# First attention: two query tiles normalised at once, and an output projection in f32

### What is the reference?

```python
qkv = layernorm(x) @ w_qkv.T
q, k, v = to_heads(qkv)                    # 16 heads x 64
q = q * cos + rotate_half(q) * sin + fenc  # the same for k
attn = softmax(q @ k.T * 64 ** -0.5)       # 512 x 512 for each sequence and head
out = (attn @ v).transpose(0, 2, 1, 3).reshape(b, n, 1024)
x = x + out @ w_out.T + b_out
x = x + ffn(layernorm(x))
x = x + chunked_attention(layernorm(x))
x = x + ffn(layernorm(x))
```

### What was edited?

The product with the values writes two query tiles into the four quarters of its PSUM bank, so the reciprocal and the multiply take four heads' columns at once, two times a step rather than four. The turned output is copied to SBUF in f32 by ScalarE and not split, and the output weights stay in f32 and unscaled: each token tile of the output projection is one f32 matmul rather than three f16 ones, and the final addition has no scaling. The split of the output weights in the preparation goes.

```diff
@@ -153,7 +153,6 @@
         w_raw = s.sb("w_raw", [P, 5 * A_INNER], F32)
-        wo_raw = s.sb("wo_raw", [P, A_PAIRS, DIM], F32)
         fourier = s.sb("fourier", [2 * FREQS, SEQ], F32)
...
@@ -191,7 +190,7 @@
         w_hi, w_lo = (wa[k][:].rearrange("p a c -> p (a c)") for k in ("w_hi", "w_lo"))
-        to_split = [(wo_raw, wa["wo_hi"], wa["wo_lo"])] + [(t, wb[f"{k}_hi"], wb[f"{k}_lo"]) for k, t in raw_b.items()]
+        to_split = [(t, wb[f"{k}_hi"], wb[f"{k}_lo"]) for k, t in raw_b.items()]
         LATER = 16 * (6 + len(raw_b) + len(tables_b))
...
@@ -204,7 +203,7 @@
                 sp.dma_start(wa["sin"][:, half, :], d["sin"][half]).then_inc(tables_in, 16)
-            for to, name in ((wo_raw, "wo_a"), (w1_raw, "w1"), (w1t_raw, "w1t"), (w2t_raw, "w2t"), (wf["b1"], "b1"),
+            for to, name in ((wa["wo"], "wo_a"), (w1_raw, "w1"), (w1t_raw, "w1t"), (w2t_raw, "w2t"), (wf["b1"], "b1"),
                              (wf["b2"], "b2")):
...
@@ -340,10 +339,9 @@
         pt_lo = s.sb("pt_lo", [P, 2, HQ, TPB, P], F16)
-        inv_sum = s.sb("inv_sum", [P, 2, HQ], F32)
+        inv_sum = s.sb("inv_sum", [P, 2 * HQ], F32)
         heads_out = s.sb("heads_out", [P, 2, TPB, P], F32)
-        ot_hi = s.sb("ot_hi", [P, SEQ], F16)
-        ot_lo = s.sb("ot_lo", [P, SEQ], F16)
+        ot = s.sb("ot", [P, SEQ], F32)
         scores = s.ps("scores", [P, 2, HQ, SEQ])
...
@@ -368,8 +366,7 @@
         v_split = s.sem("v_split")
-        ot_hi_ready = s.sem("ot_hi_ready")
-        ot_split = s.sem("ot_split")
+        ot_copied = s.sem("ot_copied")
         ones_set = s.sem("ones_set")
...
@@ -481,32 +478,32 @@
                     pe.wait_ge(v_split, g + 1)
-                at_least(pe, pv_taken, 4 * g + u)
+                if u % 2 == 0:
+                    at_least(pe, pv_taken, 2 * g + u // 2)
                 for h in range(HQ):
+                    to = pv[:, HQ * (u % 2) + h, :]
                     pe.wait_ge(pt_split[h], 4 * g + u + 1)
                     for j in range(TPB):
                         p_hi = pt_hi[:, u % 2, h, j, :]
                         p_lo = pt_lo[:, u % 2, h, j, :]
-                        pe.matmul(pv[:, h, 0:HEADCOLS], p_hi, v_hi[:, par, j, h, :], start=(j == 0), stop=False)
-                        pe.matmul(pv[:, h, 0:A_HEAD], p_hi, v_lo[:, par, j, h, :], start=False, stop=False)
-                        done = pe.matmul(pv[:, h, 0:HEADCOLS], p_lo, v_hi[:, par, j, h, :], start=False,
+                        pe.matmul(to[:, 0:HEADCOLS], p_hi, v_hi[:, par, j, h, :], start=(j == 0), stop=False)
+                        pe.matmul(to[:, 0:A_HEAD], p_hi, v_lo[:, par, j, h, :], start=False, stop=False)
+                        done = pe.matmul(to[:, 0:HEADCOLS], p_lo, v_hi[:, par, j, h, :], start=False,
                                          stop=(j == TPB - 1))
                 done.then_inc(pv_ready, 1)
 
             def turn_out(p, par):
-                pe.wait_ge(pv_taken, 4 * p + 4)
+                pe.wait_ge(pv_taken, 2 * p + 2)
                 for t in range(TPB):
                     done = pe.transpose(side[:, t * P:(t + 1) * P], heads_out[:, par, t, :], ident[:])
                 done.then_inc(side_ready, 1)
 
             def project_out(p):
-                pe.wait_ge(ot_split, p + 1)
-                pair = bass.ds(p % A_PAIRS, 1)
-                o_hi = wo_hi[:, pair, :].rearrange("p a c -> p (a c)")
-                o_lo = wo_lo[:, pair, :].rearrange("p a c -> p (a c)")
+                pe.wait_ge(ot_copied, p + 1)
+                pair = wo[:, bass.ds(p % A_PAIRS, 1), :].rearrange("p a c -> p (a c)")
                 for t in range(TPB):
                     tok = slice(t * P, (t + 1) * P)
-                    done = three_products(pe, side[:, tok], ot_hi[:, tok], ot_lo[:, tok], o_hi, o_lo)
+                    done = pe.matmul(side[:, tok], ot[:, tok], pair, start=True, stop=True)
                 done.then_inc(side_ready, 1)
...
@@ -617,9 +614,9 @@
 
-            def out_hi(p, count):
+            def copy_out(p, count):
                 act.wait_ge(side_ready, count + 1)
-                act.activation(ot_hi[:], side[:], ACT.Copy).then_inc(ot_hi_ready, 1)
+                act.activation(ot[:], side[:], ACT.Copy).then_inc(ot_copied, 1)
 
...
@@ -628,7 +625,7 @@
                     if u == 3 and not is_first(g):
-                        out_hi(g - 1, side_count(g, "ot"))
+                        copy_out(g - 1, side_count(g, "ot"))
                     probs_hi(g, u)
...
@@ -693,13 +690,13 @@
 
-            def normalise(g, par, u):
-                dve.wait_ge(pv_ready, 4 * g + u + 1)
-                dve.reciprocal(inv_sum[:, u % 2, :], pv[:, 0:HQ, A_HEAD]).then_inc(inv_ready, 1)
-                dve.wait_ge(inv_ready, 4 * g + u + 1)
-                dve.tensor_tensor(heads_out[:, par, u, :].rearrange("p (h c) -> p h c", h=HQ),
-                                  pv[:, 0:HQ, 0:A_HEAD],
-                                  inv_sum[:, u % 2, :].unsqueeze(2).to_broadcast([P, HQ, A_HEAD]),
+            def normalise(g, par, half):
+
+                dve.wait_ge(pv_ready, 4 * g + 2 * half + 2)
+                dve.reciprocal(inv_sum[:], pv[:, :, A_HEAD]).then_inc(inv_ready, 1)
+                dve.wait_ge(inv_ready, 2 * g + half + 1)
+                dve.tensor_tensor(heads_out[:, par, 2 * half:2 * half + 2, :].rearrange("p u (h c) -> p (u h) c", h=HQ),
+                                  pv[:, :, 0:A_HEAD], inv_sum[:].unsqueeze(2).to_broadcast([P, 2 * HQ, A_HEAD]),
                                   ALU.mult).then_inc(pv_taken, 1)
...
@@ -707,22 +704,11 @@
 
-            def out_lo(p):
-                dve.wait_ge(ot_hi_ready, p + 1)
-                dve.tensor_tensor(ot_lo[:], side[:], ot_hi[:], ALU.subtract).then_inc(ot_split, 1)
-
             def add_out(p, count, before):
                 dve.wait_ge(side_ready, count + 1)
                 dve.wait_ge(side_taken, before)
                 x4 = x_all[:, bass.ds(p // A_PAIRS * TPB, TPB), :].rearrange("p t c -> p (t c)")
-                dve.scalar_tensor_tensor(out=x4, in0=side[:], scalar=1.0 / WSCALE, in1=x4, op0=ALU.mult,
-                                         op1=ALU.add).then_inc(side_taken, 1)
-
-            def before_normalise(g, par, u):
-                if u > 0:
-                    normalise(g, par, u - 1)
-                elif not is_first(g):
-                    normalise(g - 1, 1 - par, 3)
+                dve.tensor_tensor(x4, side[:], x4, ALU.add).then_inc(side_taken, 1)
 
...
@@ -734,17 +720,15 @@
                     after_maxima(g, which)
-                    before_normalise(g, par, which)
+                    if which == 0 and not is_first(g):
+                        normalise(g - 1, 1 - par, 1)
                 probs_lo(g, 2)
                 after_maxima(g, 2)
-                before_normalise(g, par, 2)
-                if not is_first(g):
-                    out_lo(g - 1)
+                normalise(g, par, 0)
                 probs_lo(g, 3)
                 if not is_first(g):
                     add_out(g - 1, side_count(g, "op"), taken_count(g, "end"))
                 after_maxima(g, 3)
-                before_normalise(g, par, 3)
 
...
@@ -757,8 +741,7 @@
             def tail():
-                normalise(LAST, LAST % 2, 3)
-                out_lo(LAST)
+                normalise(LAST, LAST % 2, 1)
                 add_out(LAST, side_count(STEPS, "op"), taken_count(STEPS, "end"))
...
@@ -1654,7 +1637,7 @@
                   "w_hi": a.sb("w_hi", [P, 5, A_INNER], F16), "w_lo": a.sb("w_lo", [P, 5, A_INNER], F16),
-                  "wo_hi": a.sb("wo_hi", [P, A_PAIRS, DIM], F16), "wo_lo": a.sb("wo_lo", [P, A_PAIRS, DIM], F16),
+                  "wo": a.sb("wo", [P, A_PAIRS, DIM], F32),
                   "cos": a.sb("cos", [P, 2, SEQ], F32), "sin": a.sb("sin", [P, 2, SEQ], F32),
...
```

More of the change, by code:

```diff
@@ L321, in attention_a @@
 def attention_a(nc, x_all, ident, wa):
-    xt_hi, xt_lo, w_hi, w_lo, wo_hi, wo_lo, cos, sin, four = (
-        wa[k] for k in ("xt_hi", "xt_lo", "w_hi", "w_lo", "wo_hi", "wo_lo", "cos", "sin", "four"))
+    xt_hi, xt_lo, w_hi, w_lo, wo, cos, sin, four = (
+        wa[k] for k in ("xt_hi", "xt_lo", "w_hi", "w_lo", "wo", "cos", "sin", "four"))
     STEPS = BATCH * A_PAIRS
@@ L652, in ahead @@
                 exps(0, 0)
-            run(act, ahead, step, lambda: out_hi(LAST, side_count(STEPS, "ot")))
+            run(act, ahead, step, lambda: copy_out(LAST, side_count(STEPS, "ot")))
         @block.gpsimd
```

### Where does the old version spend its time?

How to read it: one execution, slowest core, us unless ns; L and a number is a source line. 1 busy time by engine, 2 the same in 40 slices (tenths; PEclk the granted TensorE clock), 3 DMA queues, 4 the chain that set the end, 5 groups by cost and what they waited for, 6 DMA issues and landing times. The chain is left out here.

```text
span 1631.4 us, 45744 instructions
## 1 busy us (share of the span) xinstructions
PE 1335.9 (82%) x16074; PEld 916.2 (56%) x16074; DVE 1400.1 (86%) x2660; ACT 1161.1 (71%) x2306; POOL 972.2 (60%) x804
## 2 busy tenths in 40 slices
PE   1389999999999999999999999956477777767655
PEld 0156666666666666666666666634244555545533
DVE  6678889889899899899899899979689878898688
ACT  2278888888888888888888888835267766677544
POOL 4367677677677677677677677347544423344066
PEclk9999999999999999999999999978578867788778
DMA  5000000000000000000000000000000000000001
GB/s 206 0 1 1 0 0 0 0 0 0 0 0 0 0 0 0 0 0 0 0 0 0 0 0 0 2 1 1 0 1 1 2 2 1 1 2 1 2 14 39
DMA packets 5424, 11.35 MB, mean 7 GB/s; under 512 B 1392, under 2 KB 2640, under 8 KB 5104
## 3 DMA queue, kind: packets, MB, share of 16 engines
q1 hardware_dynamic: 5072, 8.38, 1.4%
q10 hardware_dynamic: 288, 2.10, 0.4%
HBM read 8.38 MB, written 2.10 MB: 6 GB/s over the span
## 5 line engine op out<-in xcount | busy, mean ns | idle before, releaser
L596 ACT ACTIVATE ah_pt_hi<-ah_pt 128x512 f16<-128x512 f32 x512 | 279.1, 601 | 81.1 <-PE ah_pt L478 81.1
L693 DVE TENSOR_TENSOR ah_pt_lo<-ah_pt,ah_pt_hi 128x512 f16<-128x512 f32 x512 | 327.7, 681 | 9.8 <-ACT ah_pt_hi L596 9.7
L589 ACT ACTIVATE ah_probs<-ah_scores,ah_neg_max 128x512 f32<-128x512 f32 x512 | 326.5, 701 | 0.9 <-DVE ah_neg_max L687 0.7
L687 DVE TENSOR_REDUCE ah_neg_max<-ah_scores 128x2 f32<-128x1024 f32 x256 | 311.1, 1216 | 0.0
L478 PE MATMUL ah_pt<-m_ident,ah_probs 128*128 128x128 f32 x2048 | 273.4, 276 | 2.6 <-ACT ah_probs L589 2.6
L437 POOL TENSOR_TENSOR ah_rot_lo<-ah_cos_part,ah_rot_hi 128x512 f16<-128x512 f32 x126 | 145.4, 1154 | 150.2 <-ACT ah_rot_hi L606 150.2
L478 PEld LDWEIGHTS ah_pt<-m_ident,ah_probs 128*128 128x128 f32 x2048 | 223.7, 141 | 4.2 <-ACT ah_probs L589 3.1
L425 POOL TENSOR_TENSOR ah_sin_part<-ah_sin_part,aw_sin 128x512 f32<-128x512 f32 x126 | 160.0, 1270 | 109.8 <-ACT ah_sin_part L601 109.8
L490 PE MATMUL ah_pv<-ah_v_hi,ah_pt_hi 128*128 128x65 f16 x2048 | 212.5, 194 | 1.8 <-DVE ah_heads_out L700 1.5
L490 PEld LDWEIGHTS ah_pv<-ah_v_hi,ah_pt_hi 128*128 128x128 f16 x2048 | 186.8, 97 | 45.7 <-issue 28.3
L491 PE MATMUL ah_pv<-ah_v_lo,ah_pt_hi 128*128 128x64 f16 x2048 | 211.9, 192 | 0.0
(11 more groups left out here) (230 smaller groups left out, 3656.7 us busy)
## 6 DMA issues: line engine op xcount, KB each, us to landing
p_w_raw<-in_w_a SPq DMA_DIRECT2D x1, 2560.0 KB, 12.9
out_x<-m_x_all SPq DMA_DIRECT2D x8, 256.0 KB, 2.0
m_x_all<-in_x ACTq DMA_DIRECT2D x1, 1792.0 KB, 8.8
aw_cos<-in_cos SPq DMA_DIRECT2D x2, 256.0 KB, 12.8
aw_sin<-in_sin SPq DMA_DIRECT2D x2, 256.0 KB, 13.1
p_wo_raw<-in_wo_a SPq DMA_DIRECT2D x1, 512.0 KB, 13.9
m_x_all<-in_x ACTq DMA_DIRECT2D x1, 256.0 KB, 4.0
p_w_raw<-in_w SPq DMA_DIRECT2D x1, 256.0 KB, 14.1
```

The lines of the kernel that those rows point to most:

```text
L589: act.activation(probs[:, u % 2, t, :], scores[:, u % 2, t, :], ACT.Exp, bias=neg_max[:, u % 2, t:t + 1]).then_inc(exp_ready, 1)
L596: act.activation(pt_hi[:, u % 2, h, :, :], pt[:, h, :, :], ACT.Copy).then_inc(pt_hi_ready[h], 1)
L687: dve.tensor_reduce(neg_max[:, u % 2, :], scores[:, u % 2, :, :], AX.X, ALU.max, negate=True).then_inc(max_ready, 1)
L693: dve.tensor_tensor(pt_lo[:, u % 2, h, :, :], pt[:, h, :, :], pt_hi[:, u % 2, h, :, :], ALU.subtract).then_inc(pt_split[h], 1)
```

### What were the times without the change?

| | before |
|---|---|
| time, median of 3 | 1633.41 us (1629.74 to 1633.61) |
| profiled execution | 1633.2 us, span 1631.4 us |
| TensorE busy | 1335.9 us, 82% |
| VectorE busy | 1400.1 us, 86% |
| ScalarE busy | 1161.1 us, 71% |
| GpSimd busy | 972.2 us, 60% |
| mean granted TensorE clock | 0.919 |

### What happened to the run time?

Change in run time: -0.34%.

The changed kernel takes 1626.71 us (median of 8 runs, 1624.16 to 1628.61), the kernel before, in the same series, 1630.90 us (8 runs): a ratio of 0.9966, 95% interval 0.9956 to 0.9977. That is a third of a per cent, 4 us, where 55 us were forecast. The profiled execution took 1627.85 us, with a span of 1626.0 us.

What follows compares the result with a forecast made beforehand. The prediction held no engine saturated in the first attention's 64-step loop: they hand work round, VectorE with short waits. 64 x 0.85 is 54 us, plus some 1 us of preparation; 1633.4 - 55 gives 1578 us, range 1545 to 1612.

Steps and rivals of the forecast that it cites:

- What bounds the loop: First attention's loop: no engine saturated, VectorE busy 89%, TensorE 96% with modelled ends, ScalarE 82%; they hand work round.
- of up to 1.67 us I expect half, about 0.85 us a step, to reach the end: Loop step: of VectorE's 1.32 us work and up to 0.35 us wait spared, half arrives; the rest turns into waits.
- TensorE's extra work: Output projection in the loop: four f32 matmuls cost 1.04 us against 0.66 us for twelve f16 ones, 0.4 us more.
- The way to the other side: f32 matmuls cost 0.26 us a record, 1.4 us more TensorE per step; it bounds, near 1645 us; chance of slower 0.05.
- VectorE's saving as such: Loop step: low half's 691 ns goes, four reciprocal-multiply pairs become two, saving 0.63 us; together 1.32 us busy.
- The preparation: Before the first attention: one split of the output weights goes, some 1 us less.

### Why was the prediction wrong?

The main cause: TensorE sets the step in the first attention, not VectorE. The change spared VectorE 65.7 us of busy time and gave TensorE 0.3 us of work more in each of 64 steps. In the loop the first brought 23.0 us and the second cost 18.7 us; the shorter preparation brought 1.2 us, and the span fell by 5.4 us. With all of VectorE's saving and TensorE's old work the kernel took 1608.03 us; the changed kernel, which differs from that in the f32 projection, took 1626.71 us.

- **What bounds the loop: wrong.** The prediction read the busy shares, TensorE 96% and VectorE 89%, noted that the ends of the first are modelled, and concluded that no engine was saturated. Matmuls added to the changed kernel (each f32 one of the output projection run twice, 0.90 us a step) lengthened the loop by 57.6 us, all of them; matmuls taken away (0.77 us a step) shortened it by 42.1 us, 87%. A VectorE instruction of 1.63 us put into every step lengthened it by 5.5 us, 5% of it. The bound was the engine with the 96%.
- **The step that failed: "of up to 1.67 us I expect half, about 0.85 us a step, to reach the end".** 1.67 us is what VectorE is spared in a step, work and wait. With TensorE's work kept as it was, 0.37 us a step arrived, 22%. The half was a guess; no row stood behind it. What could have bounded it were TensorE's own gaps that end on VectorE. The sine projection, which waits until VectorE has taken the cosine projection out of the shared bank, started 0.63 us behind the last score matmul in one step and 1.08 in the next, and starts 0.59 us behind it after the change: 0.26 us a step. A gap ahead of the output projection gave 0.14 us. One that grew where the loop jumps back took 0.12 us of that again, and 0.05 us came from the first matmuls of the output projection.
- **Why the gap at the sine projection does not close with VectorE's load.** In the changed kernel VectorE already stands waiting when the cosine projection is done:

```profile
503.54 0.69 DVE L705 TENSOR_TENSOR ah_cos_part<-ah_side,aw_cos 128x512 f32<-128x512 f32 x1 [0.56 <-PE ah_side L144]
```

  The product takes 0.69 us, and TensorE has only 0.66 us of score matmuls to put over it and the two hand-overs. It is a round trip, and a VectorE with less to do does not make it shorter. Giving TensorE 0.36 us of other work in that place (one head's products with the values) brought 17 us, 0.28 us a step; giving it 0.72 us (both heads'), which delayed the projection, cost 9.5 us.
- **TensorE's extra work: right in size, left out of the sum.** 1.04 us had been estimated for the four f32 matmuls (2.08 us halved; the ratio of its own two rates gives 1.09) and 0.4 us for the difference; they took 0.99 us, and the loop paid 0.30 us a step. The prediction named this cost, and said that the final addition waits for it, and then did not subtract its 64 x 0.4 = 26 us from the 54 us. This term alone would have brought the forecast to about 1604 us.
- **The way to the other side: right in kind, wrong in price.** It had TensorE as the bound and the addition waiting, which is what the runs showed: the addition's waits rose from 3.5 to 6.1 us in 200. But it took 0.26 us for a record of an f32 matmul, and they start 0.11 us apart. Its 1645 us is worked out nowhere: 64 x 1.4 us is 90 us of TensorE's time, which without any saving would give some 1720 us.
- **VectorE's saving as such: right.** The wider multiply takes 424 ns where 425 were estimated, a pair takes 0.60 us where 0.58 were, and 4 x 450 + 691 - 2 x 595 = 1,301 ns of instructions a step went, where 1.32 us were forecast. (The page's busy time fell by less, 65.7 us or 1.03 us a step: neighbouring instructions overlap in the records, and it counts the overlap once.) The preparation lost 1.2 us where 1 was forecast.
- **Each half alone.** The two-tile normalisation alone took 1617.12 us, 0.990 of the kernel before in its series, the f32 projection alone 1635.36 us, 1.001 of it. The first is the whole gain, and joined to it the second gives up most of it: it trades a VectorE instruction, which has slack, for TensorE time, which has none.

The rows price the f32 matmul: 0.99 us for four, 0.25 us each, and 0.90 us for four more behind them, 0.22 us each, against 0.055 us for an f16 one, 4.5 and 4.1 times as long. The Trainium skill, "FP8 and Floating Point Precision", TensorE Precision Notes, has four passes through the array for an f32 product; the trace agrees, with a little more than four. Three f16 products are therefore cheaper than one f32 one on TensorE, as long as the engine that makes the low half has time for it.

The kernel with all of VectorE's saving and TensorE's old work keeps the low half of the turned output at zero, so its 1608.03 us serve the reckoning and are not a version to use. Whether the loop could be shortened further by placing the cosine product otherwise was not tried.

### What carries over to other kernels?

Where an engine is 96% busy by modelled ends, test it as the bound before discounting it: read its gaps from the starts of its instructions, and count as gain only what shortens a gap that ends on the engine to be spared. Compare such gaps in every step of the loop's body, since they can differ from one to the next (0.63 and 1.08 us here). Work moved onto that engine is subtracted in full in the same sum, and a change of two parts is priced part by part: here one was worth 15 us and the other took most of it back. A gap that is a round trip to another engine was closed here by other work of about its own length and not by a lighter load on the other side, and even so 0.28 us of the 0.47 us of such gaps in a step arrived.

### What did the runs show of the hardware?

The spare subtraction on VectorE, 128x512 with both inputs in SBUF, took 1633 ns on average in the loop, while subtractions of the same shape with one input in PSUM took 681. All its instances in the profile:

```profile
L729 DVE TENSOR_TENSOR ah_spare<-aw_cos x64: 681/1605/1680, 103.8 to 1061.8; 128x512 f16<-128x512 f32 x64
```

Two took 681 ns, like those with an input in PSUM; they are the last two, at 1050.66 and 1061.76 us, and GpSimd runs nothing beside either. In 61 of the other 62 a GpSimd instruction of 1.15 us that reads two tiles in SBUF had started at most 0.12 us before, and the subtraction, 1.59 to 1.68 us long, ended some 0.55 us after it. One step, and one of the two:

```profile
501.67 1.16 POOL L435 TENSOR_TENSOR ah_rot_lo<-ah_cos_part,ah_rot_hi 128x512 f16<-128x512 f32 x1
501.78 1.59 DVE L729 TENSOR_TENSOR ah_spare<-aw_cos 128x512 f16<-128x512 f32 x1
...
1050.66 0.68 DVE L729 TENSOR_TENSOR ah_spare<-aw_cos 128x512 f16<-128x512 f32 x1
```

So VectorE was held for most of the GpSimd instruction, and the GpSimd instruction took its usual time. The remaining one started at 103.75 us, while another GpSimd instruction ran until 104.27, and ended 0.54 us after it; the GpSimd instruction that started in its course, at 104.23 us, took 1.61 us where others of its line took 1.15 or 1.16. The Trainium skill, "SBUF — State Buffer", Who interferes with whom, says that a VectorE instruction with two SBUF inputs and a GpSimd instruction that reads SBUF shut each other out; the trace agrees with that. No run was made with GpSimd's work taken away; the two instances beside an idle GpSimd stand in its place.
